# A query/key projection stage, written out by hand for five engines, in a new order

## The chip, the cores and the metric

One Trainium2 chip, and of it one core. The kernel is one program of 35,009 instructions in which TensorE (PE), VectorE (DVE), ScalarE (ACT), GpSimd (POOL) and SyncE (SP, which issues the transfers) each run a list of their own, and meet only at semaphores. The metric is the device time of one execution in microseconds (us).

## The reference

Two transformer layers over 4096 tokens of width 256. The change touches one stage between them. For every token this stage finishes the linear attention of layer 1 and makes the queries, keys and values of the softmax attention that follows:

```
out  = (qf @ kv) / denom                      # linear attention, 16 heads of 16
x    = x + gate * (out.heads_merged @ wo.T + bo)  # gate is folded into wo and bo
h    = layernorm(x) * (1 + cb) + sb           # becomes the next residual
g    = rms(h, n1_w)
q, k, v = heads(g @ wq.T), heads(g @ wk.T), heads(g @ wv.T)
q, k = rms(q, qn_w), rms(k, kn_w)             # over the 16 of a head
scores = q @ k.T * 16 ** -0.5                 # the stage after
```

The stage also gives a shift for each query and head (`down`, from the norm of the weighted query and its product with its own key), which the softmax subtracts. Queries and keys are split in a rounded half and its remainder (`hi`, `lo`), turned so that heads lie on partitions, and stored to device memory (`qT`, `kT`, `shT`) for the next stage to read.

## The kernel before

The stage is `project_qkv`. The tokens are cut in 8 chunks of 512, and a chunk in 4 tiles of 128 rows. A chunk passes through in three to four steps of one loop, and in each step every engine works on up to four chunks: the one just started (`c = step`), the one before it, the one before that, and the last one, whose shift alone is left. There are 11 steps; steps 2 to 7 hold work of every kind. Each engine's list for a step is written out by hand, in one order, and an engine stands still at the first wait that isn't satisfied, whatever lies behind it. No planner sets the order.

For the chunk just started: TensorE multiplies by the stored `kvx` (L1159), VectorE divides by the denominators (L1351 to L1357), TensorE turns the result (L1190), ScalarE copies it (L1302), TensorE projects it (L1215), VectorE adds it to the residual (L1383), to which GpSimd has added the bias (L1132), SyncE stores the residual (L1084), VectorE takes the statistics (L1395, L1399), GpSimd the reciprocal root (L1134, L1136), and VectorE scales and shifts (L1414, L1432, L1435).

For the chunk one step older: ScalarE squares (L1262), GpSimd takes the root (L1121, L1123), ScalarE scales (L1276), TensorE turns (L1183), ScalarE and VectorE copy into `hT` (L1297, L1377), TensorE projects queries and keys tile by tile (L1195) and values (L1227), ScalarE keeps squares and raw values (L1311, L1312), VectorE sums the squares by head (L1390, L1404), GpSimd and ScalarE make the root (L1140, L1320), VectorE inverts it and scales queries and keys (L1419, L1427).

For the chunk two steps older: GpSimd weighs the queries (L1116) and multiplies them by the keys (L1129), ScalarE makes the halves (L1269 for keys, L1283 for queries) and VectorE their remainders (L1346, L1362), the shift is made from two sums (L1364, L1366, L1316, L1408, L1330, L1439), TensorE turns key and query halves (L1173, L1244), ScalarE and VectorE copy them out (L1291, L1371, L1335, L1444) and SyncE stores them (L1080, L1094). The chunk three steps older has its shift turned, copied and stored (L1153, L1257, L1089).

The matmul results share eight banks of one tensor, `ps`. Before, banks 0 to 3 take L1159, then the turned `xn` (0, 1) and the turned result (2, 3), then the projections of tiles 2 and 3 (0, 1) and the values (2, 3); banks 4 to 7 take the key halves, then the projections of tiles 0 and 1 (4, 5) and of the result (6, 7), then the query halves. All shared banks and buffers are guarded by waits in the lists. TensorE, VectorE and the rest begin only when the stage's constants are there (L1144, L1250, L1339).

Of the kernel before, what the change touches and what calls it, by code (L numbers as in the profile page):

```python
# [1002 lines left out]
def project_qkv(nc, d, s):  # L1003
# [4 lines left out]
    with ExitStack() as ctx:  # L1008
# [57 lines left out]
        with nc.Block() as block:  # L1066
            @block.sync
            def _(sp):
# [6 lines left out]
                for step in range(STEPS):  # L1075
                    c = step - 2
                    if live(c):
                        sp.wait_ge(kt_act, 2 * c + 2)
                        sp.wait_ge(kt_dve, 2 * c + 2)
                        sp.dma_start(qkT[1][c], turned[:, 1]).then_inc(k_stored, 16)  # L1080
                    c = step
                    if live(c):
                        sp.wait_ge(x3_ready, c * 2 + 2)
                        sp.dma_start(x3[c], X[:, c]).then_inc(x3_stored, 16)  # L1084
                    c = step - 3
                    if live(c):
                        sp.wait_ge(st_read, c + 1)
                        for t in range(TILES):
                            sp.dma_start(shT[c, t], shiftT[t * 32:(t + 1) * 32, :]).then_inc(s_stored, 16)  # L1089
                    c = step - 2  # L1090
                    if live(c):
                        sp.wait_ge(qt_act, 2 * c + 2)
                        sp.wait_ge(qt_dve, 2 * c + 2)
                        sp.dma_start(qkT[0][c], turned[:, 0]).then_inc(q_stored, 16)  # L1094
# [7 lines left out]
            def _(g):  # L1102
                g.memset(halfneg[:], -0.5).then_inc(const_set, 1)
                g.memset(s["vx"][:].rearrange("p c t n -> p (c t) n").rearrange("p a (h n) -> p a h n", h=HEADS)[:, :, :, HD], 1.0).then_inc(const_set, 1)
                g.wait_ge(loaded, 48)
                nc.gpsimd.tensor_tensor(qkw[:], qkw2[:, 0, :], qkw2[:, 1, :], ALU.mult).then_inc(const_set, 1)
                g.wait_ge(const_set, 3)
                nc.gpsimd.tensor_scalar(qkw[:], qkw[:], HD ** -0.5, None, ALU.mult).then_inc(const_set, 1)
                g.wait_ge(const_set, 4)
                for step in range(STEPS):  # L1110
                    c = step - 2
                    if live(c):
                        g.wait_ge(qk_ready, c + 1)
# [4 lines left out]
                    c = step - 1  # L1118
                    if live(c):
                        g.wait_ge(ssq_ready, c + 1)  # L1120
                        nc.gpsimd.tensor_scalar(rms[:], ssq[:], 1.0 / D, RMS_EPS, ALU.mult, ALU.add).then_inc(rms_sum, 1)  # L1121
                        g.wait_ge(rms_sum, c + 1)
                        nc.gpsimd.tensor_tensor(rms[:], rms[:], halfneg[:], ALU.pow).then_inc(rms_ready, 1)  # L1123
                    c = step - 2
                    if live(c):
                        g.wait_ge(weighed, c + 1)
                        if c:
                            g.wait_ge(own_ready, c)
                        nc.gpsimd.tensor_tensor(prod[:], qk[:, :, 0:D], qk[:, :, D:2 * D], ALU.mult).then_inc(prod_ready, 1)  # L1129
                    c = step  # L1130
                    if live(c):
                        nc.gpsimd.tensor_tensor(X[:, c], X[:, c], s["bo1"][:].unsqueeze(1).to_broadcast([P, TILES, D]), ALU.add).then_inc(bo_added, 1)  # L1132
                        g.wait_ge(stats_ready, c + 1)
                        nc.gpsimd.tensor_scalar(rstd[:], mv[:, :, 1], 1e-5, None, ALU.add).then_inc(rstd_sum, 1)  # L1134
                        g.wait_ge(rstd_sum, c + 1)
                        nc.gpsimd.tensor_tensor(rstd[:], rstd[:], halfneg[:], ALU.pow).then_inc(rstd_ready, 1)  # L1136
                    c = step - 1
                    if live(c):
                        g.wait_ge(headsq_ready, 2 * c + 2)
                        nc.gpsimd.tensor_scalar(merged(headr[:]), merged(headsq[:]), 1.0 / HD, RMS_EPS, ALU.mult, ALU.add).then_inc(headv_ready, 1)  # L1140

            @block.tensor
            def _(pe):
                pe.wait_ge(loaded, 48)  # L1144
                for step in range(STEPS):
                    if 2 <= step < NC + 2:
# [3 lines left out]
                    c = step - 3  # L1150
                    if live(c):
                        pe.wait_ge(shift_ready, c + 1)
                        nc.tensor.transpose(ps[:, 3, 288:288 + P], shift[:].rearrange("p t h k -> p (t h k)"), s["ident"][:]).then_inc(st_done, 1)  # L1153
                    for t in range(TILES):
                        if t == TILES - 1 and step >= 3:
                            pe.wait_ge(st_read, step - 2)
                        if live(step):
                            for h in range(KH):
                                last = nc.tensor.matmul(ps[:, t, h * 136:(h + 1) * 136], s["qfT"][:, step, h, t * P:(t + 1) * P], s["kvx"][:, h, :], start=True, stop=True)  # L1159
                    if live(step):  # L1160
                        last.then_inc(o_done, 1)
                    c = step - 2
                    if live(c):
                        if c:
                            pe.wait_ge(qt_act, 2 * c)
                            pe.wait_ge(qt_dve, 2 * c)
                        if step < NC + 1:
                            pe.wait_ge(x3_ready, 2 * min(step, NC))
                        pe.wait_ge(khi_ready, c + 1)
                        pe.wait_ge(klo_ready, c + 1)  # L1170
# [5 lines left out]
                    c = step - 1  # L1176
                    if live(c):
                        pe.wait_ge(xn_ready, c + 1)
                        if step < NC:
                            pe.wait_ge(on_ready, step + 1)  # L1180
                        for h in range(KH):
                            for t in range(TILES):
                                last = nc.tensor.transpose(ps[:, h, t * P:(t + 1) * P], xn[:, t, h * P:(h + 1) * P], s["ident"][:])  # L1183
                            last.then_inc(trans_done, 1)
                    c = step
                    if live(c):
                        pe.wait_ge(on_ready, c + 1)
                        for h in range(KH):
                            for t in range(TILES):
                                last = nc.tensor.transpose(ps[:, 2 + h, t * P:(t + 1) * P], o_n[:, t, h * P:(h + 1) * P], s["ident"][:])  # L1190
                            last.then_inc(ot_done, 1)

                    def project(c, t, b):
                        for k in range(KH):
                            last = nc.tensor.matmul(ps[:, b, :], hT[:, k, t * P:(t + 1) * P], wqkv[:, k, 0:2 * D], start=k == 0, stop=k == KH - 1)  # L1195
                        last.then_inc(qk_proj, 1)

                    c = step - 1
                    if live(c):
                        pe.wait_ge(hT_act, c + 1)  # L1200
                        pe.wait_ge(hT_dve, c + 1)
                        if step >= 2:
                            pe.wait_ge(kt_act, 2 * (step - 2) + 1)
                            pe.wait_ge(kt_dve, 2 * (step - 2) + 1)
                        project(c, 0, 4)
                        project(c, 1, 5)
                    c = step
                    if live(c):
                        pe.wait_ge(oT_ready, 2 * c + 2)
                        if step >= 2:  # L1210
                            pe.wait_ge(kt_act, 2 * (step - 2) + 2)
                            pe.wait_ge(kt_dve, 2 * (step - 2) + 2)
                        for t in range(TILES):
                            for k in range(KH):
                                last = nc.tensor.matmul(ps[:, 6 + t // 2, (t % 2) * D:(t % 2 + 1) * D], oT[:, k, t * P:(t + 1) * P], s["wo1"][:, k, :],  # L1215
                                                        start=k == 0, stop=k == KH - 1)
                            if t % 2:
                                last.then_inc(out_done, 1)
                    c = step - 1
                    if live(c):  # L1220
                        project(c, 2, 0)
                        project(c, 3, 1)
                        if step < NC:
                            pe.wait_ge(oT_ready, 2 * step + 2)
# [6 lines left out]
                    c = step - 2  # L1231
                    if live(c):
                        pe.wait_ge(qhi_ready, c + 1)
                        pe.wait_ge(qlo_ready, c + 1)
                        pe.wait_ge(kt_act, 2 * c + 2)
# [835 lines left out]
```

## Time and profile before

| what | us |
|---|---|
| median of three runs (2955.86 to 2960.35) | 2959.95 |
| the profiled execution's own time | 2958.73 |
| its span, first to last instruction | 2957.0 |
| the stage, from 841.60 to 1150.34 of the span | 308.74 |

The profile is of one execution on the one core. Times in its rows are microseconds from the span's start. "Busy" is the time in which an engine ran an instruction; a wait is put down to the instruction whose end came last. TensorE's granted clock is given as a share of its upper level of 2.4 GHz; the lower is 1.2 GHz. The stage that follows opens only when all five engines have ended this one.

### The profile page before, as it was taken

What the parts mean: (1) busy time and instruction counts of PE and PEld (TensorE: products, weight loads), DVE (VectorE), ACT (ScalarE), POOL (GpSimd) and SP (SyncE); (2) the same over time, 40 slices, a digit from 0 to 9 for tenths busy, and PEclk for the clock granted to TensorE, in tenths of its full rate; (3) what the DMA queues carried; (4) which work ended last, traced back from release to release, by engine and by line L of the source; (5) the groups of instructions that cost most, each with busy time, mean ns of one, the idle gap of its engine ahead of it and who ended that gap; (6) DMA issues with size and microseconds to landing.
All of it is one profiled execution on the core that took longest, in us unless ns stands there. A gap on an engine that the chain in (4) does not pass through costs nothing. (4 is left out here: it accounts for less than half of the span.)

```text
span 2957.0 us, 35009 instructions
## 1 busy us (share of the span) xinstructions
PE 2598.5 (88%) x13324; PEld 1403.6 (47%) x13324; DVE 786.1 (27%) x1774; ACT 1493.3 (50%) x2164; POOL 470.8 (16%) x497
## 2 busy tenths in 40 slices
PE   6878399985867775999999999999969999999999
PEld 3657288873445553222222222222224656556655
DVE  3445322225636663210120121021110211112111
ACT  1222022212324453999999999999952222232221
POOL 0133400007623441100100010010001000000000
PEclk8989699997878886999999999999979999999999
DMA  5922266642101225200210120010030000000000
GB/s 211 421 92 73 101 249 234 233 165 75 40 22 63 73 88 136 67 19 10 69 31 16 33 61 19 10 39 18 8 115 17 22 22 22 0 22 22 15 8 8
DMA packets 102451, 217.97 MB, mean 74 GB/s; under 512 B 16748, under 2 KB 54892, under 8 KB 99708
## 3 DMA queue, kind: packets, MB, share of 16 engines
q1 hardware_dynamic: 96140, 198.95, 20.0%
q0 software_dynamic: 6144, 16.79, 1.8%
q8 instruction: 106, 1.74, 0.2%
q14 instruction: 61, 0.50, 0.1%
HBM read 126.02 MB, written 89.72 MB: 73 GB/s over the span
## 5 line engine op out<-in xcount | busy, mean ns | idle before, releaser
L1614 ACT ACTIVATE sm_prob<-sm_s 128x1024 f32<-128x1024 f32 (+3 forms) x1152 | 985.3, 1135 | 43.0 <-PE sm_s L1576 37.4
L1592 PE MATMUL sm_o<-sm_prob,s_vx 128*17 128x512 f32 (+3 forms) x4608 | 569.2, 566 | 15.3 <-POOL sm_prob L1556 8.2
L1576 PE MATMUL sm_s<-sm_qst,sm_kst 50*128 50x512 f32 (+3 forms) x2304 | 493.2, 468 | 36.2 <-DMA sm_qst<-shT 24.5
L1576 PEld LDWEIGHTS sm_s<-sm_qst,sm_kst 50*128 50x128 f32 x2304 | 208.8, 185 | 588.6 <-ACT sm_prob L1614 523.0
L1556 POOL TENSOR_SCALAR_AFFINE_SELECT sm_prob<-sm_prob 128x512 f32<-128x512 f32 x128 | 82.0, 640 | 903.2 <-ACT sm_prob L1614 903.2
L1627 DVE COPY sm_o_sb<-sm_o 128x512 f32<-128x512 f32 x32 | 22.1, 692 | 608.6 <-PE sm_o L1592 607.5
L1631 DVE RECIPROCAL sm_o_n<-sm_den 128x512 f32<-128x512 f32 x32 | 107.3, 3353 | 277.4 <-DMA sm_den<-den 277.4
L1930 DVE SCALAR_TENSOR_TENSOR s_xres<-f_dn,f_we,s_xres 128x192 f32<-128x192 f32 x128 | 47.5, 414 | 494.1 <-PE f_dn L1793 494.1
L1592 PEld LDWEIGHTS sm_o<-sm_prob,s_vx 128*17 128x17 f32 x4608 | 76.5, 95 | 163.3 <-issue 128.2
L696 PE MATMUL ex_u<-ex_xT,ex_w 128*128 128x256 f32 x624 | 142.9, 383 | 0.0
L735 ACT ACTIVATE ex_hid<-ex_u,ex_w 128x256 f32<-128x256 f32 x78 | 32.7, 470 | 216.8 <-PE ex_u L696 216.8
L709 PE MATMUL ex_d<-ex_w,ex_hid 128*128 128x256 f32 x624 | 140.9, 379 | 0.0
L709 PEld LDWEIGHTS ex_d<-ex_w,ex_hid 128*128 128x128 f32 x624 | 118.6, 190 | 16.1
L696 PEld LDWEIGHTS ex_u<-ex_xT,ex_w 128*128 128x128 f32 x624 | 116.9, 192 | 14.6
L847 POOL DMA_INDIRECT lk_yg<-xs,s_pos x64 | 63.3, 989 | 329.5 <-POOLq L187 311.1
L1779 PE MATMUL f_up<-f_hT,f_w_e_w 128*128 128x512 f32 x256 | 112.5, 592 | 0.0
L1779 PE MATMUL f_up<-f_ha,f_w_e_l 128*128 128x512 f32 x256 | 111.2, 592 | 0.0
L1779 PE MATMUL f_up<-f_hc,f_w_e_l 128*128 128x512 f32 x256 | 111.2, 592 | 0.0
L1871 ACT ACTIVATE f_ha<-f_up 128x512 f32<-128x512 f32 x64 | 37.4, 596 | 120.5 <-PE f_up L1779 120.5
L1793 PE MATMUL f_dn<-f_downs,f_hb 128*128 128x192 f32 x512 | 85.8, 326 | 0.0
L1793 PEld LDWEIGHTS f_dn<-f_downs,f_hb 128*128 128x128 f32 x512 | 83.5, 190 | 4.3 <-issue 4.3
L1195 PE MATMUL pq_ps<-pq_wqkv,pq_hT 128*128 128x512 f32 x128 | 68.7, 689 | 17.1 <-DVE pq_hT L1377 17.1
(285 smaller groups left out, 3156.0 us busy)
## 6 DMA issues: line engine op xcount, KB each, us to landing
xs<-l_zeros SPq DMA_DIRECT2D x16, 2176.0 KB, 49.5
ex_w<-w2s SPq DMA_DIRECT2D x39, 640.0 KB, 5.8
ex_w<-in_w SPq DMA_DIRECT2D x39, 514.0 KB, 3.7
ex_xt<-xs SPq DMA_DIRECT2D x39, 256.0 KB, 2.7
xs<-ex_y SPq DMA_DIRECT2D x39, 256.0 KB, 2.4
kT<-pq_turned SPq DMA_DIRECT2D x8, 1024.0 KB, 4.4
qT<-pq_turned SPq DMA_DIRECT2D x8, 1024.0 KB, 4.1
sm_kst<-kT SPq DMA_DIRECT2D x64, 128.0 KB, 3.1
```

What stands on the lines that cost most here:

```text
L696: last = nc.tensor.matmul(ps_u[2 * (n % 2) + j // 2][:, j % 2, :], w1[:, n % WR, k * H0 + j * P:k * H0 + (j + 1) * P], xT[:, n % 2, k, :], ...
L709: last = nc.tensor.matmul(ps_d[n % 2][:, t, :], hid[:, n % 2, k, t * P:(t + 1) * P], w2[:, n % WR, k * D:(k + 1) * D], start=k == 0, stop= ...
L847: g.indirect_dma_start(yg[:, c % YR, t, r, :], None, d["xs"], bass.IndirectOffsetOnAxis(s["pos"][:, c, t, r:r + 1], 0)).then_inc(gathered[ ...
L1195: last = nc.tensor.matmul(ps[:, b, :], hT[:, k, t * P:(t + 1) * P], wqkv[:, k, 0:2 * D], start=k == 0, stop=k == KH - 1)
L1556: nc.gpsimd.affine_select(out=blk, in_=blk, compare_op=ALU.is_ge, fill=0.0, base=0, pattern=[[0, GH], [1, P]], channel_multiplier=-1).then ...
L1576: last = nc.tensor.matmul(ps_s[m % PAIRS][:, a, q0:], kst[64 * a:64 * a + 50, g % 2, pair, kc * CH + j * P:kc * CH + (j + 1) * P], qst[64 ...
L1592: last = nc.tensor.matmul(ps_o[u % 2][32 * h:32 * h + VW, q0:], vx[:, kc, j, (g * GH + h) * VW:(g * GH + h + 1) * VW], prob[:, n % RING, h ...
L1614: nc.scalar.activation(prob[:, n % RING, 2 * pair:2 * pair + 2, q0:], ps_s[(2 * n + pair) % PAIRS][:, :, q0:], ACT.Exp).then_inc(exp_done, 1)
L1631: nc.vector.reciprocal(o_n[:], den[:]).then_inc(rec_ready, 1)
L1779: last = nc.tensor.matmul(up_ps[u % 4][:], w[name][:, k, j * P:(j + 1) * P], buf[src][:, k, :], start=k == 0, stop=k == kt - 1)
L1793: last = nc.tensor.matmul(down_ps[p][:, t % 2, :], buf[src][:, k, t * P:(t + 1) * P], downs[:, e, k, :], start=k == 0, stop=k == HT - 1)
L1930: last = nc.vector.scalar_tensor_tensor(X[:, c, t, MASKED:], down_ps[p][:, t % 2, :], we[:, t, st[1]:st[1] + 1], X[:, c, t, MASKED:], ALU. ...
```

## The change

All four compute lists and SyncE's are written in a new order; every computing instruction stays, with its shape. The loop keeps its 11 steps. `new`, `mid`, `old` and `last_c` are the chunks of this step, one, two and three steps back. The new order of one full step:

| engine | before | after |
|---|---|---|
| TensorE | shift turned, L1159, key halves (old), `xn` (mid), result (new), q/k tiles 0 and 1, result projected, q/k tiles 2 and 3, values, query halves | shift turned, L1159, `xn` (mid), result (new), q/k tiles 0 and 1, result projected, key halves (old), q/k tiles 2 and 3, values, query halves |
| ScalarE | shift, squares (mid), key half, `xn`, query half and squares, key copies, `hT`, `oT`, four tiles kept, two roots, values, shift half, query copies | shift, `xn` (mid), key half, `hT`, `oT`, query half and squares, tiles 0 and 1 kept, root, key copies, shift half, tiles 2 and 3 kept, values 0, squares (of `new`, same step), values 1, root, query copies |
| VectorE | key remainder, division, query remainder, two sums, key copies, `hT`, residual add, sums, statistics, `down`, scale, inverse and L1427 (mid), L1432, L1435, shift, query copies | inverse and L1427 (now `old`, a step later, first), division, `hT`, key and query remainder, two sums, sum, `down`, residual add, statistics, shift, key copies, scale, L1432, L1435, sum, query copies |
| GpSimd | weighing, root, product, bias add, root, head mean | root, bias add, weighing, product, root, head mean |
| SyncE | `kT`, residual, shift, `qT` | shift, residual, `kT`, `qT` |

Banks: `xn` turned goes to 4 and 5, the result turned to 6 and 7, all four q/k tiles to 0 and 1 in turn, the projected result and then the values to 2 and 3; key and query halves stay on 4 to 7. At the start TensorE and VectorE no longer wait for the constants: TensorE does in step 1, and GpSimd makes the query weights in step 1. The core of the diff, with "..." where lines are left out and leading blanks cut:

```diff
 @block.gpsimd
-    g.wait_ge(loaded, 48)
-    nc.gpsimd.tensor_tensor(qkw[:], qkw2[:, 0, :], qkw2[:, 1, :], ALU.mult).then_inc(const_set, 1)
...
+    g.wait_ge(const_set, 2)
+        if live(mid):
+            g.wait_ge(ssq_ready, mid + 1)
...
+        if live(new):
+            nc.gpsimd.tensor_tensor(X[:, new], X[:, new], s["bo1"][:].unsqueeze(1).to_broadcast([P, TILES, D]), ALU.add).then_inc(bo_added, 1)
+        if step == 1:
+            g.wait_ge(loaded, 48)
...
+        if live(old):
+            g.wait_ge(qk_ready, old + 1)
...
+        if live(mid):
+            g.wait_ge(headsq_ready, 2 * mid + 2)
+            if mid:
+                g.wait_ge(qk_ready, mid)
 @block.tensor
-    pe.wait_ge(loaded, 48)
...
+        if live(new):
+            if new:
+                pe.wait_ge(x3_ready, 2 * new)
...
+        if live(last_c):
+            pe.wait_ge(qt_act, 2 * last_c + 2)
+            pe.wait_ge(qt_dve, 2 * last_c + 2)
+        if live(mid):
+            if mid == 0:
+                pe.wait_ge(loaded, 48)
+            pe.wait_ge(xn_ready, mid + 1)
...
+        if live(old):
+            pe.wait_ge(khi_ready, old + 1)
+            pe.wait_ge(klo_ready, old + 1)
...
+        if live(mid):
+            pe.wait_ge(raw_ready, 4 * mid + 2)
+            pe.wait_ge(square_done, 4 * mid + 2)
+            project(mid, 2, 0)
+            project(mid, 3, 1)
 @block.scalar
-    act.wait_ge(const_set, 4)
...
+    act.wait_ge(loaded, 48)
...
+        if live(mid):
+            keep_raw(mid, 2)
+            keep_raw(mid, 3)
+            keep_v(mid, 0)
+        if live(new):
+            act.wait_ge(h4_ready, new + 1)
+            for t in range(TILES):
+                last = nc.scalar.activation(junk[:, t, :], X[:, new, t, :], ACT.Square, accum_out=ssq[:, t:t + 1])
             last.then_inc(ssq_ready, 1)
...
+        if live(mid):
+            keep_v(mid, 1)
+            act.wait_ge(headv_ready, mid + 1)
+            nc.scalar.activation(headr[:], headr[:], ACT.Sqrt).then_inc(headr_sqrt, 1)
 @block.vector
-    v.wait_ge(const_set, 4)
-    v.wait_ge(loaded, 48)
...
+        if live(old):
+            v.wait_ge(headr_sqrt, old + 1)
+            nc.vector.reciprocal(headr[:], headr[:]).then_inc(headr_ready, 1)
...
+            nc.vector.tensor_tensor(by_head(qk[:]), by_head(raw[:]),
+                                    merged(headr[:]).unsqueeze(2).to_broadcast([P, TILES * 2 * HEADS, HD]), ALU.mult).then_inc(qk_ready, 1)
+        if live(new):
+            v.wait_ge(o_done, new + 1)
...
+            v.wait_ge(x3_stored, new * 16 + 16)
+            nc.vector.tensor_tensor(X[:, new], xh[:], wide(s["sb1"][:]), ALU.add).then_inc(h4_ready, 1)
+        if live(mid):
+            v.wait_ge(square_done, 4 * mid + 4)
             nc.vector.tensor_reduce(merged(headsq[:, 2:4, :]), by_head(sq[:, 2:4, :]), AX, ALU.add).then_inc(headsq_ready, 1)
```

## Rows read from the trace of the kernel before

**Rows 1.** stage windows: stretch, length, PE, PEld, DVE, ACT, POOL busy, PEclk, DMA, GB/s.

```profile
897.45:1100.80 203.35, 151.78 (x661) 114.04 (x661) 137.68 (x202) 96.69 (x215) 82.68 (x67) 0.85 0.21 74
1100.80:1150.34 49.54, 27.04 (x107) 20.22 (x107) 24.75 (x29) 21.35 (x45) 12.64 (x12) 0.71 0.30 110
```

**Rows 2.** timeline of VectorE, L1435 in steps 0, 1 and 7: start, duration.

```profile
867.21 1.22 DVE L1435 TENSOR_TENSOR s_xres<-pq_xh,s_sb 128x1024 f32<-128x1024 f32 x1
...
895.82 1.63 DVE L1435 TENSOR_TENSOR s_xres<-pq_xh,s_sb 128x1024 f32<-128x1024 f32 x1
...
1099.17 1.63 DVE L1435 TENSOR_TENSOR s_xres<-pq_xh,s_sb 128x1024 f32<-128x1024 f32 x1
```

**Rows 3.** waits of VectorE from 897.45 to 1100.80: total us, times, longest.

```profile
DVE s_xres L1383 <- PE pq_ps L1215: 47.6, 12, 8.3
DVE pq_halves L1346 <- ACT pq_halves L1269: 13.8, 6, 2.7
DVE pq_headsq L1404 <- ACT pq_sq L1311: 3.1, 6, 0.5
```

**Rows 4.** waits of TensorE over the same stretch.

```profile
PE pq_ps L1153 <- DVE pq_shift L1439: 24.9, 5, 5.0
PE pq_ps L1195 <- DVE pq_hT L1377: 14.7, 6, 3.5
```

**Rows 5.** timeline of SyncE and TensorE where the stage opens.

```profile
841.61 0.33 SPq L1070 DMA_DIRECT2D pq_wqkv<-in_wqkv  x1
...
846.23 3.99 PE L1159 MATMUL pq_ps<-s_kvx,s_qfT 128*128 128x136 f32 x16 [12.64 <-DMA pq_nw<-in_nw]
```

**Rows 6.** lines of the stage by form: busy us, mean ns, idle before.

```profile
L1427 DVE TENSOR_TENSOR pq_qk<-pq_raw,pq_headr 128x2048 f32<-128x2048 f32 x8 | 18.3, 2292 | 0.3
...
L1346 DVE TENSOR_TENSOR pq_halves<-pq_qk,pq_halves 128x1024 fp32r<-128x1024 f32 x8 | 10.0, 1245 | 16.6 <-ACT pq_halves L1269 16.6
L1357 DVE TENSOR_TENSOR pq_o_n<-pq_ps,pq_rden 128x1024 f32<-128x1024 f32 x8 | 9.8, 1224 | 0.3
...
L1324 ACT ACTIVATE s_vx<-pq_ps 128x512 f32<-128x512 f32 x16 | 9.4, 589 | 3.0 <-PE pq_ps L1227 3.0
...
L1283 ACT ACTIVATE pq_halves<-pq_qk 128x1024 fp32r<-128x1024 f32 x8 | 8.4, 1045 | 2.0 <-POOL pq_qk L1116 2.0
...
L1419 DVE RECIPROCAL pq_headr<-pq_headr 128x128 f32<-128x128 f32 x8 | 7.6, 945 | 0.6 <-ACT pq_headr L1320 0.6
...
L1320 ACT ACTIVATE pq_headr<-pq_headr 128x128 f32<-128x128 f32 x8 | 2.5, 309 | 7.3 <-POOL pq_headr L1140 7.3
```

**Rows 7.** timeline of ScalarE: first and last of four squares, L1262.

```profile
897.48 0.42 ACT L1262 ACTIVATE pq_junk<-s_xres 128x256 bf16<-128x256 f32 x1 [5.11 <-DVE s_xres L1435]
...
899.00 0.19 ACT L1262 ACTIVATION_READ_ACCUMULATOR pq_junk<-s_xres 128x1 f32 x1
```

**Rows 8.** timeline of GpSimd: the bias add of step 1.

```profile
871.51 2.35 POOL L1132 TENSOR_TENSOR s_xres<-s_xres,s_bo 128x1024 f32<-128x1024 f32 x1
```

**Rows 9.** timeline of GpSimd and VectorE in the stage's tail.

```profile
1126.12 2.29 DVE L1427 TENSOR_TENSOR pq_qk<-pq_raw,pq_headr 128x2048 f32<-128x2048 f32 x1
...
1132.33 2.37 POOL L1129 TENSOR_TENSOR pq_prod<-pq_qk 128x1024 f32<-128x1024 f32 x1
...
1133.38 2.41 DVE L1362 TENSOR_TENSOR pq_halves<-pq_qk,pq_halves 128x1024 fp32r<-128x1024 f32 x1 [1.71 <-ACT pq_halves L1283]
```

**Rows 10.** the line L1116 alone: durations in ns, least, median, most.

```profile
L1116 POOL TENSOR_TENSOR pq_qk<-pq_qk,pq_qkw x32: 719/728/1709, 894.7 to 1130.5; 128x256 f32<-128x256 f32 x32
```

**Rows 11.** timeline of TensorE in two neighbouring steps.

```profile
977.13 3.67 PE L1195 MATMUL pq_ps<-pq_wqkv,pq_hT 128*128 128x512 f32 x8 [1.45 <-DVE pq_hT L1377]
980.64 3.62 PE L1215 MATMUL pq_ps<-s_wo,pq_oT 128*128 128x256 f32 x16
...
1009.80 6.41 PE L1195 MATMUL pq_ps<-pq_wqkv,pq_hT 128*128 128x512 f32 x8 [3.46 <-DVE pq_hT L1377]
```

**Rows 12.** transfers: issues, KB each, median us to landing.

```profile
x<-s_xres SPq DMA_DIRECT2D x8, 512.0 KB, 3.0
```

More of the change, by code:

```diff
@@ L1143, in _, with project @@
             def _(pe):
-                pe.wait_ge(loaded, 48)
+                def project(c, t, b):
+                    for k in range(KH):
+                        last = nc.tensor.matmul(ps[:, b, :], hT[:, k, t * P:(t + 1) * P], wqkv[:, k, 0:2 * D], start=k == 0, stop=k == KH - 1)
+                    last.then_inc(qk_proj, 1)
                 for step in range(STEPS):
+                    new, mid, old, last_c = step, step - 1, step - 2, step - 3
                     if 2 <= step < NC + 2:
@@ L1158, in _ @@
                             for h in range(KH):
-                                last = nc.tensor.matmul(ps[:, t, h * 136:(h + 1) * 136], s["qfT"][:, step, h, t * P:(t + 1) * P], s["kvx"][:, h, :], start=True, stop=True)
-                    if live(step):
+                                last = nc.tensor.matmul(ps[:, t, h * 136:(h + 1) * 136], s["qfT"][:, new, h, t * P:(t + 1) * P], s["kvx"][:, h, :], start=True, stop=True)
                         last.then_inc(o_done, 1)
-                    c = step - 2
@@ new lines, in _ @@
+                    if live(mid):
+                        pe.wait_ge(hT_act, mid + 1)
+                        pe.wait_ge(hT_dve, mid + 1)
+                        project(mid, 0, 0)
+                        project(mid, 1, 1)
+                    if live(new):
+                        pe.wait_ge(oT_ready, 2 * new + 2)
+                        for t in range(TILES):
+                            for k in range(KH):
+                                last = nc.tensor.matmul(ps[:, 2 + t // 2, (t % 2) * D:(t % 2 + 1) * D], oT[:, k, t * P:(t + 1) * P], s["wo1"][:, k, :],
+                                                        start=k == 0, stop=k == KH - 1)
+                            if t % 2:
+                                last.then_inc(out_done, 1)
@@ L1175, in _ @@
                             last.then_inc(kt_done, 1)
[L1176 to L1224, printed above, removed]
+                    if live(mid):
[3 more added lines that the diff above has]
+                        project(mid, 3, 1)
+                        if live(new):
+                            pe.wait_ge(x3_ready, 2 * new + 2)
@@ L1325, in _ @@
-                    c = step - 2
-                    if live(c):
-                        act.wait_ge(down_ready, c + 1)
-                        if c:
-                            act.wait_ge(st_done, c)
-                        nc.scalar.activation(shift[:, :, :, 0].bitcast(F32R), down[:], ACT.Copy, scale=-1.0).then_inc(shi_ready, 1)
-                        if c:
-                            act.wait_ge(q_stored, 16 * c)
-                        for g in (0, 2):
-                            act.wait_ge(qt_done, 4 * c + g + 1)
+                            last = nc.scalar.activation(xn[:, t, :], X[:, mid, t, :], ACT.Copy, scale=rms[:, t:t + 1])
@@ new lines, in _ @@
+                    if live(mid):
+                        if mid:
+                            act.wait_ge(headsq_ready, 2 * mid)
+                            act.wait_ge(qk_ready, mid)
+                        keep_raw(mid, 0)
+                        keep_raw(mid, 1)
+                    if live(old):
+                        act.wait_ge(qn_ready, old + 1)
+                        nc.scalar.activation(top[:], top[:], ACT.Sqrt, scale=float(HD)).then_inc(root_ready, 1)
+                        if old:
+                            act.wait_ge(k_stored, 16 * old)
+                        for g in (0, 2):
+                            act.wait_ge(kt_done, 4 * old + g + 1)
+                            nc.scalar.activation(turned[:, 1, g, :], ps[:, 4 + g, :], ACT.Copy).then_inc(kt_act, 1)
+                        act.wait_ge(down_ready, old + 1)
+                        if old:
+                            act.wait_ge(st_done, old)
+                        nc.scalar.activation(shift[:, :, :, 0].bitcast(F32R), down[:], ACT.Copy, scale=-1.0).then_inc(shi_ready, 1)
@@ L1384, in _ @@
                                                     ALU.add).then_inc(x3_ready, 1)
[L1385 to L1393 removed]
+                        v.wait_ge(x3_ready, new * 2 + 2)
```

380 lines of the change are left out of this document (157 added, 223 removed).

## The prediction

> **What bounds the kernel now.** The last stages of the kernel run after a meeting of all engines and hold nothing of this change, so I read the stage by itself: first its windows, then VectorE's timeline, the waits of VectorE and TensorE, and TensorE's timeline.
>
> From the end of L1435 in step 1 to its end in step 7 lie six full steps, 203.35 us, 33.9 each. In them VectorE is busy 137.68, TensorE 151.78 (at a mean granted clock of 0.85), ScalarE 96.69, GpSimd 82.68 [rows 1, 2]. No engine is full. The question is whose waits make up the step. VectorE has three: 47.6 for the projected result (L1383), 13.8 for ScalarE's key halves (L1346), 3.1 for squares (L1404), together 64.5 [rows 3]. Busy and waiting come to 202.2 of 203.35: VectorE's list, run in its order, is the step, 22.95 busy, 10.75 waiting and 0.2 of small gaps.
>
> TensorE waits too, and these are the other half of the same ring: 24.9 in five steps for the shift (L1153, 5.0 each), which VectorE makes as almost the last thing of its step, and 14.7 for `hT` (L1195), which VectorE copies only behind the key copies [rows 4]. So TensorE starts a step when VectorE has ended the last, and VectorE then waits 8 us for what TensorE projects. The reader is to see two engines that take turns.
>
> **What the edits do.** *The opening.* TensorE's first instruction starts at 846.23, held by the load of the constants; SyncE issues that load at 841.61, when the stage opens [rows 5]. L1159 needs none of it. It starts 4.6 earlier, and the chain of step 0, in which each operation waits for the one before, follows. ScalarE still waits for the constants, but has its first work only some 7 us after L1159's start. 4.6 off.
>
> *Step 1.* It lasted 29.0 (868.43 to 897.45 [rows 2]). VectorE's L1419 and L1427, 0.95 and 2.29 [rows 6], leave it, and with them 0.4 of L1435, which was 1.63 beside weighing and 1.22 without [rows 2]. One sum over heads, 1.2, is put behind L1435; it had covered most of GpSimd's root, which now shows with 0.2. 4.7 off. GpSimd's query weights (two instructions on 16 columns) come here behind the bias add, with nothing queued.
>
> *A full step*, counted from the end of L1435. Work is unchanged: 22.95 and 0.2 of gaps, less 0.4 of L1435, 22.75. What waits are left?
>
> First, L1419 now opens the step and needs ScalarE's root. ScalarE does four squares, 1.71 [rows 7], a value copy 0.59 and the root 0.31 [rows 6]: 2.6. VectorE has a sum and two copies to do meanwhile, 2.4. Wait 0.2. The table load that the first root brings with it, in step 1, falls into the next wait.
>
> Second, L1427 is ready at 2.6 + 0.95 = 3.55. GpSimd's bias add now stands right behind its root; in step 1 of before, where nothing held it, it began 3.08 after L1435 and took 2.35 [rows 2, 8], so it ends at 5.45. Both read two operands from SBUF, as L1362 and L1129 do. In the tail L1362, 1.23 where nothing stands beside it, took 2.41: it started 1133.38 and ended 1135.79, 1.09 after GpSimd's product L1129 ended at 1134.70 [rows 9]. It stood until GpSimd had ended. I take the same here: wait 1.9, L1427 ends at 7.7. The Trainium skill ("SBUF — State Buffer", section "Who interferes with whom") says that a VectorE instruction with two SBUF inputs contends with a GpSimd instruction that reads SBUF, and that whichever issues first keeps the shared port for its whole instruction; this speaks against putting the two side by side. The trace agrees, with the 1.09 above. By the page L1427 ends at 7.7; if the two shared at the ratio of L1435, 1.63 to 1.22, it would end at 6.6, and six steps would be 6.6 shorter.
>
> Third, the query remainder. From 7.7 VectorE has the division (three instructions, 2.0, the last of them L1357), the `hT` copy 0.74 and the key remainder 1.25 [rows 6]: 11.7. Meanwhile the result, ready at 9.7, is turned (1.04) and copied by ScalarE until 11.5, and only then the query half, 1.05 [rows 6], until 12.55. Weighing, four times 0.73 [rows 10] from 7.7, is done by 10.65 and isn't what is late. But the product behind it, 2.37 [rows 9], stands in the same way until the key remainder has ended at 11.7, and ends at 14.05. VectorE waits 0.85 and then 1.5, 2.35.
>
> Fourth, the residual add. The projections follow TensorE's turning at 10.75: a pair of tiles 3.67, then the result 3.62 [rows 11], so 18. VectorE has by then the remainder, two sums, a sum and `down`, and comes at 19.1. The 8 us of before are gone. This holds at the upper clock level. Ahead of the pair TensorE now stands about 3.2 us, for the division; after 3.46 the pair took 6.41, after 1.45 it took 3.67 [rows 11]. With 2.74 more for the pair and 0.9 for the turning, the second half of the result comes at 21.5 against 19.8: wait 1.7.
>
> Sum: 22.75 + 0.2 + 1.9 + 2.35 = 27.2 at the upper level, 28.9 at the lower. Steps of before alternated between the two, and the gap of 3.2 is nearer to 3.46, but the low stretch would begin with the turning and so end earlier in the pair. I take 28.0.
>
> *At nothing.* Key halves turned behind the result: they are ready at 11.7 and TensorE comes at 18; their copies are wanted by VectorE at some 21 to 22. If TensorE were 3 late, the copies would wait, 1 at most. All four tiles through banks 0 and 1: the second pair waits until ScalarE has kept the first (from 13.6, four instructions of some 0.55: 15.8), and TensorE comes behind the key halves at 20. SyncE: residual ahead of `kT`; it is issued at some 20, lands 3.0 later [rows 12], and L1435 asks at 25.5; `kT` and the four shift stores, behind and ahead of it, are asked for a step later. GpSimd's head mean waits for L1427 of the same step, long past. The root at the statistics (1.3 on GpSimd) is covered by shift and key copies.
>
> *The tail.* It took 49.54 from the last L1435 [rows 1], and the last L1427 ended 27.6 into it (1128.4) [rows 9]. In the new order step 8 opens with the inverse and L1427 of chunk 6, but has no bias add; walked in the same way, the last L1427 ends at 27.8, and behind it the lists are the same. I take 0, bounds 2 either way.
>
> **The sum.** Six steps of 33.9 − 28.0: 35.3. With 4.6 and 4.7: 44.6. The profiled execution took 2958.73 (1.73 around its span of 2957.0), so 2914.1. The median of the runs, 2959.95, is 1.2 above it: 2915.
>
> **The rivals.** *Shorter:* GpSimd's adds do not hold VectorE. For it: the division ran beside GpSimd at its usual time; against it: [rows 9]. The step is 27.2 − 1.9 − 1.5 = 23.8, 60.6 + 9.3 off: 2890.
>
> *Longer:* the lower clock holds beyond the first pair, or weighing takes 3.9, if one of its four takes 1.71 as the longest of them did [rows 10], with the product and the query remainder behind it. The step is 30 to 31, 6 × 3.4 + 9.3 off: 2930.
>
> *Slower, TensorE becomes the bound.* It does 151.78 / 6 = 25.3 a step now [rows 1] and would have 4.8 of gaps left (3.2 for the division, 0.8 each for `xn` and the shift's copy). Its work is in smaller pieces in the first 10 us, so the low level may spread. It decides from a step of 33.9 + 9.3 / 6 = 35.4, thus from 5.3 of more work at the low level. With pairs, result and values all low it is 12.7 more, a step of 42.8 and 2958.7 + 53 − 9 = 3003. Against it: the pairs, result and values stand in a row of 18 us without a wait, and in the step of [rows 11] whose result stands there the result ran at the upper level, 3.62.
>
> *Nothing:* the wait returns at the seam. Root, inverse and L1427 now stand in a ring through ScalarE's squares and GpSimd's sums; if each crossing of that ring cost so much more than I found that the seam took 8 instead of 2, the step would be as before.
>
> **How the numbers follow.** The forecast (steps of 27.2 to 28.9, tail 2 either way): 61 in 100, by itself 2908 to 2922. Shorter 11, longer 18, TensorE the bound 5, nothing 5. Two in ten may be left out: the far part of the shorter case and the last two; 2898 to 2935. A measurement of this kernel tells about 0.2%, 6 us, from no change. Shorter, forecast and longer are all faster: 0.90; nothing gives 0.05 the same; the bound 0.05 slower.
>
> **What would show it.** L1159 of step 0 near 842; L1435 to L1435 of 27 to 29; VectorE's wait for the projected result under 2 a step in place of 8, and in its place L1427 recorded with some 4 us, the bias add beside it; TensorE's longest wait ahead of the result's turning, no longer ahead of the shift. The prediction is wrong if VectorE still waits at the residual add, if a pair of tiles runs low in every step and the result with it, or if L1419 waits far more than 0.2 for its root.

## The result and the profile after

The changed kernel takes 2910.93 us (median of four runs, 2909.76 to 2913.82); the kernel before took 2960.15 beside it (2955.86 to 2961.06). The ratio is 0.9838, 95% interval 0.9821 to 0.9855: 49.2 us faster, where 2915 was forecast. The span of the profiled execution is 2908.2 (2957.0 before), its mean granted clock 0.942 (0.935).

Line numbers from here on are the changed kernel's. The scaling of queries and keys, L1427 before, is L1327; the add that ends a chunk's VectorE work, L1435, is L1399; the query remainder, L1362, is L1351; the residual add, L1383, is L1369; the result's turning, L1190, is L1178.

The stage windows of the changed kernel, six full steps and the tail (columns as in [rows 1]):

```profile
889.84:1052.62 162.78, 137.36 (x659) 103.35 (x660) 144.21 (x204) 97.42 (x214) 66.61 (x66) 0.93 0.26 93
1052.62:1103.90 51.28, 27.78 (x126) 20.32 (x124) 30.11 (x31) 23.06 (x49) 14.05 (x14) 0.73 0.29 106
```

Six steps took 162.78 against 203.35: 27.13 each, 40.6 off. The clock in them rose from 0.85 to 0.93. The tail took 51.28 against 49.54. The starts of L1399 in steps 0, 1 and 7 mark the stretches, each counted from its end (VectorE's timeline, to be held against [rows 2]):

```profile
865.20 1.23 DVE L1399 TENSOR_TENSOR s_xres<-pq_xh,s_sb 128x1024 f32<-128x1024 f32 x1
...
888.62 1.22 DVE L1399 TENSOR_TENSOR s_xres<-pq_xh,s_sb 128x1024 f32<-128x1024 f32 x1
...
1051.40 1.22 DVE L1399 TENSOR_TENSOR s_xres<-pq_xh,s_sb 128x1024 f32<-128x1024 f32 x1
```

Now the opening, TensorE's first instruction (timeline):

```profile
844.18 0.33 SPq L1070 DMA_DIRECT2D pq_wqkv<-in_wqkv  x1
...
844.22 3.56 PE L1161 MATMUL pq_ps<-s_kvx,s_qfT 128*128 128x136 f32 x16 [8.06 <-PEq L187]
```

It starts as the stage opens, not 4.6 us later as in [rows 5]. From the opening to the end of step 0's L1399 (866.43) are 22.25 us, against 26.82 from 841.61 to 868.43: 4.6 off. Step 1 took 23.41 against 29.02: 5.6 off. With the tail's −1.7 the four parts are 49.0; the stage as a whole, from its opening to the next stage's first instruction, took 259.7 against 308.7. In these two profiles the stages ahead of it, which hold nothing of the change, took 2.6 more, and those behind it 2.4 less, so that the whole gain and the stage's agree.

VectorE's waits over the six steps (total, times, longest), then TensorE's:

```profile
DVE pq_halves L1351 <- ACT pq_halves L1270: 9.2, 6, 1.7
DVE pq_headr L1319 <- ACT pq_headr L1304: 2.7, 1, 2.7
DVE pq_turned L1408 <- PE pq_ps L1221: 1.8, 4, 0.5
DVE pq_xh L1393 <- POOL pq_rstd L1131: 1.4, 6, 0.2
DVE s_xres L1369 <- PE pq_ps L1189: 1.2, 4, 0.4
```

```profile
PE pq_ps L1178 <- DVE pq_o_n L1338: 17.8, 6, 3.3
PE pq_ps L1161 <- ACT s_vx L1235: 3.7, 1, 3.7
PE pq_ps L1172 <- ACT pq_xn L1250: 3.2, 5, 0.7
PE pq_ps L1153 <- ACT s_vx L1235: 1.4, 1, 1.4
```

The 47.6 for the projected result [rows 3] are 1.2; TensorE no longer waits for the shift [rows 4] but ahead of the result's turning, 3.3 in five of the six steps. The 3.7 came once, in the first of them. VectorE's list is still the step: 24.03 busy, 2.72 waiting, 0.4 of gaps, 27.13 on the mean (26.86 in the first of the six steps, 27.28 in the last). But "busy" now holds time in which it stood. The timeline of one step, all engines:

```profile
945.28 1.50 DVE L1408 COPY pq_turned<-pq_ps 128x512 f32<-128x512 f32 x2 [0.45 <-PE pq_ps L1221]
...
946.77 2.36 POOL L1110 TENSOR_TENSOR s_xres<-s_xres,s_bo 128x1024 f32<-128x1024 f32 x1
...
947.67 3.61 DVE L1327 TENSOR_TENSOR pq_qk<-pq_raw,pq_headr 128x2048 f32<-128x2048 f32 x1
...
953.32 1.97 PE L1178 MATMUL pq_ps<-s_ident,pq_o_n 128*128 128x128 f32 x8 [3.27 <-DVE pq_o_n L1338]
...
953.84 1.38 DVE L1349 TENSOR_TENSOR pq_halves<-pq_qk,pq_halves 128x1024 fp32r<-128x1024 f32 x1
954.21 3.23 POOL L1126 TENSOR_TENSOR pq_prod<-pq_qk 128x1024 f32<-128x1024 f32 x1
...
955.08 4.28 PE L1142 MATMUL pq_ps<-pq_wqkv,pq_hT 128*128 128x512 f32 x8
...
956.90 1.63 DVE L1351 TENSOR_TENSOR pq_halves<-pq_qk,pq_halves 128x1024 fp32r<-128x1024 f32 x1 [1.68 <-ACT pq_halves L1270]
...
959.20 3.62 PE L1189 MATMUL pq_ps<-s_wo,pq_oT 128*128 128x256 f32 x16
```

GpSimd's bias add (L1110) runs from 946.77 to 949.13. L1327, which needs 2.29, is recorded with 3.61 and ends at 951.28, 2.15 after the bias add. GpSimd's product (L1126), 2.36 by itself (run 8), is recorded with 3.23: VectorE's key remainder (L1349) runs when it starts, and the product ends 2.22 after that. The query remainder (L1351, 1.23 by itself) starts while the product runs, is recorded with 1.63 and ends 1.09 after it. TensorE has idled 3.27 ahead of L1178, which takes 1.97; the first pair of tiles behind it takes 4.28, and the result 3.62. The granted clock is 0.50 in L1178, 0.83 in the pair and 1.00 in the result.

### The profile page after: what moved, and what is told of

Its sections match the earlier page's. It is cut to its first block and busy times, and to the rows that moved or that the text cites. A ratio compares the mean times of both kernels' runs of the same rounds, so it can differ in the third digit from the quotient of the medians.

```text
span 2908.2 us, 35015 instructions
## 1 busy us (share of the span) xinstructions
PE 2580.6 (89%) x13324; PEld 1390.4 (48%) x13324; DVE 793.0 (27%) x1774; ACT 1493.4 (51%) x2164; POOL 452.8 (16%) x497
## 5 line engine op out<-in xcount | busy, mean ns | idle before, releaser
L1743 PEld LDWEIGHTS f_up<-f_ha,f_w_e_l 128*128 128x128 f32 x256 | 48.6, 190 | 61.2 <-issue 61.2
## 6 DMA issues: line engine op xcount, KB each, us to landing
xs<-l_zeros SPq DMA_DIRECT2D x16, 2176.0 KB, 49.2
```

What stands on the lines that cost most here:

```text
L1743: last = nc.tensor.matmul(up_ps[u % 4][:], w[name][:, k, j * P:(j + 1) * P], buf[src][:, k, :], start=k == 0, stop=k == kt - 1)
```

## The experiments

Every edit is made to the changed kernel unless said otherwise. A step is the distance between two starts of the add that ends it; for runs 2, 4, 8 and 9 it is given for the steady steps behind the first of the six, which lie up to 0.5 below the mean of all six, for the others as that mean. The ratios of the runs that lie near each other have intervals that overlap; there the stage and the step in the profile tell them apart, not the whole time.

**1. The opening's wait back.**

```diff
 @block.tensor
+    pe.wait_ge(loaded, 48)
```

> The changed kernel, with TensorE's wait for the constants put back at the opening. Theory: step 0 is one chain, so the wait is paid in full. From the stage's opening to the end of step 0's last scaling (L1399) the changed kernel takes 22.25 us; with the wait 26.8 (4.6 more), and the steps behind it stay at 27.1. Rival: the load or the first steps hide it; 22.3 to 23 and nothing more.

One run: 2910.89, no more than the changed kernel. The stages ahead were 2.15 us quicker in this profile and those behind 2.3, so I read the stage. Its opening and TensorE's first instruction (timeline):

```profile
842.03 0.33 SPq L1070 DMA_DIRECT2D pq_wqkv<-in_wqkv  x1
...
846.77 3.89 PE L1163 MATMUL pq_ps<-s_kvx,s_qfT 128*128 128x136 f32 x16 [12.76 <-DMA pq_nw<-in_nw]
```

Opening to the end of step 0: 27.35 against 22.25, 5.1 where 4.6 was expected; steps 27.15, the stage 265.1 against 259.7. The wait is paid in full: TensorE starts 4.7 later after the opening, and its first product took 3.89 in place of 3.56.

**2. Bias add behind GpSimd's product.**

```diff
 @block.gpsimd
-    if live(new): nc.gpsimd.tensor_tensor(X[:, new], ...)   # bias add, behind the root
...
     nc.gpsimd.tensor_tensor(prod[:], ...)                    # product
+    if live(new): nc.gpsimd.tensor_tensor(X[:, new], ...)
```

> The changed kernel, with GpSimd's bias add moved behind its product of queries and keys, so that it no longer runs beside L1327. Theory (VectorE's L1327 stands until the bias add has ended): L1327 goes from 3.6 back to 2.29 us, nothing else takes the 1.3 up, the step goes from 27.1 to 25.8, and six steps and the one behind make about 8 us: 0.9972 of the changed kernel, near 2903. Rival 1 (the two share, and the 3.6 has another cause): L1327 stays at 3.6, no change. Rival 2 (TensorE's projected result is the next limit, close behind): L1327 falls, but VectorE then waits 1.3 more a step for the result, and the step stays at 27.

2899.78 (ratio to before 0.9814, 0.979 to 0.9839), a steady step 25.0, better than the 25.8 expected, the stage 250.8. One step's timeline:

```profile
947.32 2.29 DVE L1326 TENSOR_TENSOR pq_qk<-pq_raw,pq_headr 128x2048 f32<-128x2048 f32 x1
...
951.65 1.09 PE L1177 MATMUL pq_ps<-s_ident,pq_o_n 128*128 128x128 f32 x8 [1.42 <-DVE pq_o_n L1337]
...
952.55 3.22 POOL L1124 TENSOR_TENSOR pq_prod<-pq_qk 128x1024 f32<-128x1024 f32 x1
952.58 3.60 PE L1141 MATMUL pq_ps<-pq_wqkv,pq_hT 128*128 128x512 f32 x8
...
954.40 2.46 DVE L1350 TENSOR_TENSOR pq_halves<-pq_qk,pq_halves 128x1024 fp32r<-128x1024 f32 x1 [0.84 <-ACT pq_halves L1269]
...
955.74 3.35 POOL L1126 TENSOR_TENSOR s_xres<-s_xres,s_bo 128x1024 f32<-128x1024 f32 x1
```

The scaling (L1326 here) takes 2.29. From the end of the add (943.88) to its end are 5.73, in the changed kernel 7.59 (943.69 to 951.28): 1.86 less. Of these, 1.32 is the shorter record; for the other 0.54 VectorE came to the scaling earlier, as its query copies no longer waited for TensorE (L1408 above, 0.45). In the changed kernel that wait cost nothing, since the bias add set the end of the scaling anyway: in run 7, where it is gone too and the bias add is not, the scaling is recorded with 4.13, 1.84 too long, and ends no earlier. So the hold cost 1.86 a step. The other 0.3 of the 2.15 that this step lost is the second half of the residual add, which no longer waits; TensorE's turning (1.09) and pair (3.60) ran at the upper level behind a shorter gap. The product now holds the query remainder for 1.23 (2.46), and the bias add, which starts while that remainder runs, is itself recorded with 3.35.

**3. The scaling back in its own step**, ahead of L1396, with the second head sum ahead of it and ScalarE's root ahead of its squares.

```diff
 @block.vector
-    if live(old):  # root awaited, inverse, scaling
...
+    if live(mid):  # second head sum, root awaited, inverse, scaling
     # ahead of the last two adds of new
```

> The changed kernel, with one part undone: queries and keys are inverted and scaled (L1319, L1327) in the step of their projection again, ahead of the last two scalings of the residual, as before the change; ScalarE's root moves ahead of its squares for it. All else is new. Theory (the step is the ring from L1399 through squares, projection and residual add back to L1399, and VectorE's scaling counts only where it lies inside that ring): the sum and the scaling, with the root between them, lengthen the ring by 5.4, of which about 3.5 come back because the division no longer stands behind the scaling: a step of 29, about 11 us more, near 2922. Rival 1 (only VectorE's busy time counts): 27 or less. Rival 2 (the later scaling is the whole gain): the step of before, 33.9, near 2951.

2927.55 (0.9907, 0.9882 to 0.9932), step 30.1, a little worse than expected. Its waits over six steps (VectorE, then TensorE):

```profile
DVE pq_rden L1320 <- PE pq_ps L1161: 32.6, 6, 6.5
...
PE pq_ps L1153 <- ACT s_vx L1235: 28.3, 5, 5.9
```

ScalarE's second value copy stands behind the squares, which wait for the later add, and TensorE's next step stood 5.7 in the mean for that copy, 5.9 at the longest. So this run mixes two causes and doesn't tell whether the place of the scaling matters; the next one does.

**4. The same with both value copies ahead of the squares.**

```diff
 @block.scalar  # against run 3
     keep_v(mid, 0)
+    root
+    keep_v(mid, 1)
     squares of new
-    keep_v(mid, 1)
```

> The third run again (query and key scaling back in its own step, ahead of the sums and the residual add of nothing else), with both value copies of ScalarE ahead of its squares, so that the copy for which TensorE's next step stood 5.9 us a step in that run is early. If that copy was what held the third run at 30.1 us a step, a steady step comes out near 27.8 us and the kernel near 2914 us, within 0.2% of the changed kernel: then a later scaling by itself gives little here. If the later scaling is itself a gain of the change, a step stays at 29.5 us or more and the time near 2925 us.

2926.43 (0.9896, 0.9879 to 0.9912), step 29.6: the value copy was not the cause, and the theory with 27.8 falls. With the scaling in its old place a step is 2.5 longer, although nothing holds the scaling there (2.29). VectorE's and TensorE's timelines show why:

```profile
955.49 1.23 DVE L1402 TENSOR_TENSOR s_xres<-pq_xh,s_sb 128x1024 f32<-128x1024 f32 x1
...
959.63 1.27 PE L1161 MATMUL pq_ps<-s_kvx,s_qfT 128*128 128x136 f32 x4 [5.52 <-ACT pq_shiftT L1244]
...
960.94 0.23 DVE L1319 TENSOR_SCALAR pq_rden<-pq_ps 128x64 f32<-128x64 f32 x1 [3.03 <-PE pq_ps L1161]
...
961.70 1.94 PE L1172 MATMUL pq_ps<-s_ident,pq_xn 128*128 128x128 f32 x8 [0.80 <-ACT pq_xn L1250]
...
963.68 0.75 DVE L1333 TENSOR_SCALAR pq_hT<-pq_ps,pq_nw 128x512 f32<-128x512 f32 x1 [0.67 <-PE pq_ps L1172]
```

From the end of L1402 (956.72) the next chunk's squares, root, scaling and turning take 6.96 until `hT` can be copied (L1333). VectorE has 3.3 of work in them, copies and the division, and idles 3.7. The later scaling puts the sum, inverse and L1327, 4.4 of work, into that seam. In the changed kernel the seam is 9.49 long (943.69 to 953.18), 1.9 of it because of the hold. Not all of the 2.5 is the place alone: TensorE idled 5.52 here for ScalarE's copy of the turned shift, which also stands behind the squares, and then turned `xn` at the lower level (granted clock 0.50), in 1.94 for 1.07 in the changed kernel. An estimate: without these 0.87, 1.6 of the 2.5 would be left; no run moved that copy.

**5. Key halves turned early**, with the key remainder ahead of the division, the turning ahead of `xn`, the copies ahead of `hT` and the banks of before.

```diff
 @block.tensor
+    if live(old):  # key halves turned
     if live(mid):  # xn turned
...
     # result projected
-    if live(old):  # key halves turned
```

> The changed kernel, with the other part undone: key halves are made, turned and copied ahead of the turned residual and of the copies into hT again, with the banks dealt as before the change; the scaling stays a step late. Theory: key remainder, key turning and key copies (1.25 and 1 of waiting, 1.9, 1.3) go back into the ring ahead of the projection, and the projected result comes some 4 later; VectorE meets it at 21 to 22 in place of 19: a step of 29 to 30, 12 to 18 us more, 2923 to 2929. Rival 1 (the late keys are the whole gain): 33.9, near 2951. Rival 2 (the order of the keys is hidden anyway): 27.1, no change.

2932.34 (0.9924, 0.9898 to 0.995), step 30.7, where 29 to 30 was expected. TensorE stands 5.4 a step ahead of its first key half, 5.7 at the longest, for VectorE's key remainder (waits, six steps):

```profile
PE pq_ps L1171 <- DVE pq_halves L1341: 32.6, 6, 5.7
...
DVE pq_xh L1405 <- POOL pq_rstd L1131: 8.7, 6, 1.4
```

The key part is worth 3.5 a step, the scaling 2.5 with what it brings along. Together that is 6.0 of the 6.8 that the steps lost, if the two add up, which no run shows; where the last 0.8 sits was not tried.

**6. All four key copies on ScalarE.**

```diff
 @block.vector
-    for g in (1, 3): nc.vector.tensor_copy(turned[:, 1, g, :], ps[:, 4 + g, :])
 @block.scalar
-    for g in (0, 2):
+    for g in range(GROUPS):
```

> The changed kernel, with all four copies of the turned key halves on ScalarE; VectorE loses its two, 1.27 us a step. If VectorE's copies only fill its time until GpSimd's root (L1393 starts 1.3 us after them in the changed kernel's order), the wait for that root grows by what they leave and a step gains 0.3 us at most: 2909 to 2912 us. If VectorE's busy time itself sets the step, 1.27 us a step go, about 8 in all: 2903 us.

2910.0 (0.9835, 0.9816 to 0.9855), step 27.2. VectorE lost 1.28 of work a step and gained nothing: its wait for GpSimd's root went from 0.23 to 1.2 (7.1 in six steps), the rest into smaller waits. Its busy time alone isn't the bound.

**7. TensorE's gap filled** with 22 transposes that nothing reads.

```diff
 @block.tensor  # ahead of the result's turning
+    if live(old):
+        for i in range(22):
+            nc.tensor.transpose(ps[:, 6 + i % 2, 0:P], xn[:, 0, 0:P], s["ident"][:])
```

> The changed kernel, with 22 extra transposes of 128 x 128 on TensorE in its gap of 3.3 us ahead of the result's turning (extra work whose output nothing reads). If that gap is what drops the granted clock of the turning and of the query/key products behind it (turning 1.97 against 1.09 us, products 4.1 to 4.4 against 3.60), both come out at the upper level, the residual add is waited for less, and a step takes 26.2 to 26.8 instead of 27.15 us: 2906 to 2909 us. If the level costs nothing, a step stays at 27.1 to 27.2 us; if the extra transposes run past the division that the turning waits for, a step is longer by the overrun.

2906.39 (0.983, 0.9813 to 0.9846), 3.6 below run 6, which ran on the same chip and whose steps are those of the changed kernel; run 6's own times spread over 6.9, so the profile decides. The stage took 257.3 against 259.7. The hold and TensorE in one step (timeline):

```profile
975.29 2.36 POOL L1110 TENSOR_TENSOR s_xres<-s_xres,s_bo 128x1024 f32<-128x1024 f32 x1
...
975.66 4.13 DVE L1330 TENSOR_TENSOR pq_qk<-pq_raw,pq_headr 128x2048 f32<-128x2048 f32 x1
...
978.41 2.56 PE L1177 MATMUL pq_ps<-s_ident,pq_xn 128*128 128x128 f32 x22
...
981.84 1.09 PE L1181 MATMUL pq_ps<-s_ident,pq_o_n 128*128 128x128 f32 x8 [0.86 <-DVE pq_o_n L1341]
...
982.76 3.60 PE L1142 MATMUL pq_ps<-pq_wqkv,pq_hT 128*128 128x512 f32 x8
```

The gap is 0.86, turning and pair run at the upper level in every step (granted clock 0.98 over the six, 0.93 in the changed kernel), VectorE's wait at the residual add is gone, and a step is 26.86, just over the 26.2 to 26.8 expected. So the low stretch cost 0.3 a step on the mean, 0.4 in the last three.

**8. Product behind the query remainder, bias add behind the product** (against run 2; the next chunk's bias, a step ahead).

```diff
 @block.gpsimd
+    g.wait_ge(qlo_ready, old + 1)
     nc.gpsimd.tensor_tensor(prod[:], ...)
-    if live(new): nc.gpsimd.tensor_tensor(X[:, new], ...)
...
+    if step == 0:
+        for c in (0, 1): nc.gpsimd.tensor_tensor(X[:, c], ...)
...
+    if step and live(step + 1): nc.gpsimd.tensor_tensor(X[:, step + 1], ...)
 @block.vector  # sum of the product behind the first head sum
```

> The second run (bias add behind GpSimd's product) one step further: GpSimd's product waits for VectorE's query remainder, the bias add follows it, and VectorE sums the product after its first head sum. If each of the two engines' large instructions was held by the other's, the query remainder takes 1.6 us with a wait of 0.8 at most, and nothing of VectorE stands longer than its own time: 24.0 to 24.5 us a step against 25.4 in the second run, 2892 to 2896 us. If the product now comes late for its sum, a wait of 1 us or more appears there and the time stays at 2899 to 2903 us.

2901.7 (0.9812, 0.9795 to 0.9829), step 25.2 where 24.0 to 24.5 was expected: a miss. The hold had moved (timeline of one step):

```profile
979.09 1.23 DVE L1355 TENSOR_TENSOR pq_halves<-pq_qk,pq_halves 128x1024 fp32r<-128x1024 f32 x1 [0.85 <-ACT pq_halves L1274]
...
980.48 2.36 POOL L1128 TENSOR_TENSOR pq_prod<-pq_qk 128x1024 f32<-128x1024 f32 x1 [3.33 <-DVE pq_halves L1355]
...
982.80 2.38 POOL L1130 TENSOR_TENSOR s_xres<-s_xres,s_bo 128x1024 f32<-128x1024 f32 x1
...
984.20 1.05 DVE L1368 SCALAR_TENSOR_TENSOR pq_down<-pq_top,pq_own 128x64 f32<-128x64 f32 x1
```

The query remainder takes its 1.23, the product its 2.36. But the bias add now runs from 982.80 to 985.18, and L1368, an instruction of 0.2 on two operands in SBUF, stands ahead of the residual add until 985.25.

**9. The bias add behind that instruction too** (against run 8, the seventh in the text below).

```diff
 @block.gpsimd
     if step and live(step + 1):
+        if live(old): g.wait_ge(down_ready, old + 1)
         nc.gpsimd.tensor_tensor(X[:, step + 1], ...)
```

> The seventh run's order of GpSimd's product and bias add, with the bias add waiting further, for VectorE's combination of the two head sums (the instruction of 0.2 us on two SBUF operands, L1368 of that run, which stood 1.05 us there and ended 0.07 us after the bias add). If GpSimd's add held that small instruction too, it takes 0.2 us here, the residual add behind it starts as TensorE's second half of the result ends, and a steady step takes 24.3 to 24.5 us in place of 25.2, the kernel 2895 to 2898 us. The residual add reads one operand from SBUF and one from PSUM; it now has the bias add beside it: if an operation on one SBUF operand is held as well, the add takes 2 us or more in place of 1.27 and a step stays at 25.0 to 25.5 us, 2900 to 2903 us.

2894.88 (0.9789, 0.9766 to 0.9813), a step 24.36, the stage 244.0: the fastest version here, 14.5 below the changed kernel by the ratios to before (0.9838 − 0.9789, of 2960). One step's timeline:

```profile
981.68 0.23 DVE L1370 SCALAR_TENSOR_TENSOR pq_down<-pq_top,pq_own 128x64 f32<-128x64 f32 x1
981.83 1.28 DVE L1375 TENSOR_TENSOR s_xres<-s_xres,pq_ps 128x512 f32<-128x512 f32 x2
981.99 2.38 POOL L1132 TENSOR_TENSOR s_xres<-s_xres,s_bo 128x1024 f32<-128x1024 f32 x1 [1.66 <-DVE pq_down L1370]
...
985.36 1.04 POOL L1137 TENSOR_TENSOR pq_rstd<-pq_rstd,pq_halfneg 128x4 f32<-128x4 f32 x1
```

L1370 takes 0.23. The residual add (L1375, one operand in SBUF, one in PSUM) takes 1.28 for its two halves (1.27 in run 8, where the bias add has ended), with the bias add beside it for all but its first 0.16; the bias add, which started second, takes its 2.38. VectorE waits 0.85 a step for ScalarE's query half and 0.25 for GpSimd's root, and else runs.

## Why the prediction held, step by step

- **Opening, step 1, tail.** 4.6, 4.7 and 0 were forecast; 4.6, 5.6 and −1.7 came. By run 1 the opening's wait is worth 5.1; that the change shows 4.6 is the wait and some luck, as the clock's level moved between the instructions of step 0 (the result took 6.41 at 0.57 for 5.27 at 0.69 before, its turning 1.36 at 0.75 for 1.97 at 0.50). In step 1 I had left out that its first pair ran faster, 3.60 for 4.59. In the tail the last L1327 ended 28.5 into it, not 27.8. And the lists behind it are not the same, though I had said so: the key copies, now behind the shift, ended 11.7 after the last L1327, in the kernel before 10.8.
- **The residual add.** Forecast: the 8 us wait goes. It went, to 0.2 a step. Turning the keys early again makes a step 3.5 longer (run 5), scaling in its old place 2.5 (run 4).
- **L1327 behind the bias add.** Forecast: 1.9 held, end at 7.7. It ended at 7.59, and runs 2 and 7 measured the hold as 1.86. Its start was 3.97, not 3.55, for the wait of the query copies that I had put at nothing; as the bias add sets the end, this cost nothing there. The shared speed would have ended it at 6.6, or at 6.3 if the ratio holds only while both run, which I had not worked out. The rule of the Trainium skill cited ahead ("SBUF — State Buffer", section "Who interferes with whom") agrees with the trace, and the ratio of shared speed does not: L1327 ended 2.15 after the bias add, nearly its own 2.29. The rival *Shorter* falls for the kernel as changed; its 23.8 a step is about what run 9 reaches once the holds are gone, 24.36. What spoke for it, the division at its usual time beside GpSimd, is no case against the hold: its long instruction reads PSUM and one operand in SBUF, as the residual add of run 9 does.
- **The query remainder.** 2.35 were forecast as wait and hold; 1.68 and 0.4 came, 2.08 (in the first of the six steps 0.84 and 1.23, the same sum).
- **The step that was mis-sized is the fourth.** I took the midpoint of the upper and the lower clock level, 28.0, from a pair at 6.41 [rows 11]. The low stretch did begin with the turning, but it ended inside the pair, 4.28, and the result was at 3.62: the second half of the residual add waited 0.2 to 0.4, not 1.7. Run 7 prices the level at 0.3 a step where I had taken 0.8. The step at the upper level was forecast with 27.2 and is 26.86. The difference in all six steps, 40.6 for 35.3, is 3.2 from the level and 2.0 from the upper figure. That is 5.2, more than the miss of 4 us: step 1 adds 0.9 to it and the tail takes 1.7 off, so the total came out nearer than its terms by luck.
- **The rivals.** *Longer* and *TensorE the bound* needed pairs low throughout, or for *Longer* a weighing of 3.9 in all; the clock over the steps rose from 0.85 to 0.93, and the four parts of the weighing took 2.78 together in the step shown. *Nothing* needed 8 at the seam; the root was waited for once, 2.7 in the first of the six steps, in which ScalarE loads the root's table for 1.28, and else not. I had put that load at nothing; the step with it is no longer than the others, 26.86.

That VectorE's busy time sets the step is true only of the list as a whole: run 6 took 1.28 out of it for nothing, since the list waits for GpSimd's root right behind.

## What to carry to other kernels

When two engines take turns in a ring, look for work of another chunk that can stand in the seam where one waits for the other; here 4.4 us of it went where 3.7 were idle (run 4). When two lists are reordered, go through which instructions on two SBUF operands will then stand beside a GpSimd instruction, and move GpSimd's to where VectorE reads at most one: a hold that is removed in one place comes back at the next such instruction, however small. Ask of a gain in busy time what the engine waits for next.

## What the runs showed of the hardware

- The hold works both ways, and a short instruction is held like a long one: VectorE's 0.2 us instruction was recorded with 1.05 (run 8), its scaling of 2.29 with up to 4.14; GpSimd's product took 3.23 for 2.36, and its bias add 3.35 (run 2). It did not touch VectorE's residual add on one SBUF and one PSUM operand (run 9). The Trainium skill says that a VectorE instruction with at most one SBUF input does not contend with GpSimd outside VectorE's two-port modes ("SBUF — State Buffer", section "Who interferes with whom"). Run 9 agrees, with 1.28 and 2.38 side by side.
- A recorded duration can be mostly standing: in the changed kernel the scaling's records lie between 2.29 and 4.14 for the same work.
- After an idle stretch of 3.27 the next 1.97 us of TensorE ran at the lower level (granted clock 0.50), and the pair behind it came back to the upper in its course (0.83); after 0.86 (run 7) and 1.42 (run 2) nothing fell (1.00). In the kernel before, a pair stayed low nearly throughout after 3.46 (0.55, [rows 11]). The length of the last gap alone does not decide: in the changed kernel's tail a pair took 6.20 (0.58) after only 1.64, with an idle 2.50 shortly ahead of that.
